# A three-layer graph kernel: strips stored by piece, dense passes spread over fewer turns, chunk updates given turns of their own

## What was changed

1. `strip_dram` is laid out by pass and piece. A store of a strip writes 14 runs of 896 bytes per partition where it wrote one run of 12,544 bytes; a load of a piece reads one run of 14,336 bytes per partition where it read 16 runs of 896 bytes.
2. The 392 items are placed in the slots up to turn 59 where they went up to turn 63. The four passes are complete at the start of turns 42, 48, 54 and 60 where it was 43, 50, 57 and 64.
3. The chunks of the dense part (0 to 7) get a turn of their own where one is free before turn 63. Before, the updates stood as turn: chunks, 40: 8; 43: 1, 9; 45: 10; 46: 11; 48: 12; 50: 2, 3, 13; 52: 14; 54: 15; 55: 16; 57: 4, 5, 17; 58: 18; 60: 19; 61: 20; 63: 21; 64: 0, 6, 7, 22; 65: 23; 66: 24. With the change they stand 40: 8; 42: 1; 43: 9; 45: 10; 46: 11; 48: 12; 49: 2; 50: 13; 51: 3; 52: 14; 54: 15; 55: 16; 56: 4; 57: 17; 58: 18; 59: 5; 60: 6, 7, 19; 61: 20; 62: 0; 63: 21; 64: 22; 65: 23; 66: 24.

```diff
@@ -189,7 +189,7 @@
     first_slot = first_dense * TURN_GROUPS + 1
-    until_slot = (turns - 3) * TURN_GROUPS
+    until_slot = (turns - 7) * TURN_GROUPS
@@ -203,6 +203,14 @@
     ready_at = [pass_end[pass_of[c]] if c < dense_chunks else turn_end[c + 1] for c in plain]
+    taken = set(ready_at[dense_chunks:])
+    for p in range(passes_of):
+        for c in plain[:dense_chunks]:
+            if pass_of[c] == p:
+                free = [i for i in range(ready_at[c], turns - 3) if i not in taken]
+                if free:
+                    ready_at[c] = free[0]
+                    taken.add(free[0])
     dense_order = sorted(plain, key=lambda c: (ready_at[c], c))
@@ -227,7 +235,7 @@
-    strip_dram = nc.dram_tensor("strip_dram", (strips, P, src_blocks, STRIP), BF16, kind="Internal").ap()
+    strip_dram = nc.dram_tensor("strip_dram", (passes_of, pieces, P, PASS_STRIPS, PIECE * STRIP), BF16, kind="Internal").ap()
@@ -1131,6 +1139,11 @@
+        def store_strip(act, q, s):
+
+            to = strip_dram[s // PASS_STRIPS, :, :, s % PASS_STRIPS, :].rearrange("n p w -> p n w")
+            act.dma_start(to, strip_buf[:, q, :, :].rearrange("p (n c) w -> p n (c w)", c=PIECE)).then_inc(strip_stored[q], 16)
+
@@ -1145,12 +1158,10 @@
                 if j == MANY_BANDS:
                     gate(act, (rest_made, typed_rest_made + 2 * MANY_BANDS))
-                    act.dma_start(strip_dram[rest_strip].rearrange("p c w -> p (c w)"),
-                                  strip_buf[:, 1, :, :].rearrange("p c w -> p (c w)")).then_inc(strip_stored[1], 16)
+                    store_strip(act, 1, rest_strip)
                 if at == STRIP - BAND:
                     gate(act, (build_out, typed_out + 2 * (j + 1) + 1))
-                    act.dma_start(strip_dram[k].rearrange("p c w -> p (c w)"),
-                                  strip_buf[:, q, :, :].rearrange("p c w -> p (c w)")).then_inc(strip_stored[q], 16)
+                    store_strip(act, q, k)
@@ -1234,10 +1245,8 @@
-            ns, c0 = PASS_STRIPS, n * PIECE
-            sp.dma_start(strip_in[:, q, 0:ns, :, :].rearrange("p s c w -> p s (c w)"),
-                         strip_dram[p * PASS_STRIPS:p * PASS_STRIPS + ns, :, c0:c0 + PIECE, :].rearrange(
-                             "s p c w -> p s (c w)")).then_inc(piece_in[q], 16)
+            sp.dma_start(strip_in[:, q, :, :, :].rearrange("p s c w -> p (s c w)"),
+                         strip_dram[p, n].rearrange("p s w -> p (s w)")).then_inc(piece_in[q], 16)
```

## The program it belongs to

```python
# twice: messages by edge type, summed at dst, then a GRU cell
trans = jnp.einsum('nh,tdh->tnd', h, edge_W[l])
agg = jax.ops.segment_sum(trans[edge_type, src], dst, num_segments=num_nodes)
h = relu(_gru_cell(agg, h, ...))
# then, after a residual and a layernorm, three convolutions
def conv(x, W, R, act):
    h = x @ W
    msg = h[row] * norm[:, None]
    agg = jax.ops.segment_sum(msg, col, num_segments=n)
    if R is not None:
        agg = agg + x @ R
    return relu(agg) if act else agg
```

## The kernel as it stood

| | us |
|---|---|
| median of 3 runs | 7347.91 (7333.47 to 7351.36) |
| the profiled execution, its own time | 7332.77 |
| its span in the profile | 7331.0 |
| PE busy in the span | 5697.0 (78%) |
| GpSimd (POOL) busy | 5123.0 (70%) |
| VectorE (DVE) busy | 3452.4 (47%) |
| first and last start of a dense matmul (L1277) | 4530.5 and 7249.9 |
| DMA queue q1 from 4500 us on | 442741 packets, 489.12 MB, 54.9% of 16 engines |

### One profiled run, no edit

How to read it: one execution, slowest core, us unless ns; L and a number is a source line. 1 busy time by engine, 2 the same in 40 slices (tenths; PEclk the granted TensorE clock), 3 DMA queues, 4 the chain that set the end, 5 groups by cost and what they waited for, 6 DMA issues and landing times. The chain is left out here.

```text
span 7331.0 us, 94495 instructions
## 1 busy us (share of the span) xinstructions
PE 5697.0 (78%) x28295; PEld 3425.9 (47%) x28295; DVE 3452.4 (47%) x11822; ACT 1087.4 (15%) x2147; POOL 5123.0 (70%) x5102
## 2 busy tenths in 40 slices
PE   8767677777778777666777777898878888788887
PEld 4334444444444455444444444454545555445554
DVE  2477556666666411566766763223332323323334
ACT  5222111122222200122222221000000000000000
POOL 0577777777776577777777665776657766677776
PEclk9888788888989788788888887999979989889997
DMA  7433222333334355233333334787757777577775
GB/s 256 147 116 110 79 90 89 107 124 117 122 129 136 133 170 181 89 112 113 122 119 116 121 118 146 219 260 238 233 180 227 240 230 231 178 223 243 231 241 162
DMA packets 770762, 1191.00 MB, mean 162 GB/s; under 512 B 102560, under 2 KB 590175, under 8 KB 762055
## 3 DMA queue, kind: packets, MB, share of 16 engines
q1 hardware_dynamic: 565799, 719.69, 30.1%
q0 software_dynamic: 162688, 333.51, 16.4%
q10 hardware_dynamic: 41760, 131.67, 4.8%
HBM read 854.40 MB, written 330.06 MB: 162 GB/s over the span
## 5 line engine op out<-in xcount | busy, mean ns | idle before, releaser
L1361 POOL DMA_INDIRECT rows<-type_table,idx x2984 | 3101.0, 1039 | 1127.4 <-issue 904.0
L1361 POOL DMA_INDIRECT rows<-conv_table,idx x2100 | 1998.8, 952 | 853.1 <-issue 607.5
L829 PE MATMUL bank<-onehot,rows 128*128 128x128 f32 x10168 | 1690.6, 307 | 774.5 <-DMA rows<-type_table,idx 395.1
L829 PEld LDWEIGHTS bank<-onehot,rows 128*128 128x128 f32 x10168 | 1476.8, 212 | 999.0 <-DMA rows<-type_table,idx 446.2
L1277 PE MATMUL bank<-sums 128*128 128x512 bf16 x7056 | 1667.9, 390 | 18.6 <-DVE sums L1299 10.5
L868 DVE TENSOR_TENSOR sums<-sums,bank 128x128 f32 x1271 | 362.7, 285 | 2418.8 <-PE bank L829 2348.0
L1034 PE MATMUL bank<-sums 128*128 128x392 bf16 x3838 | 947.1, 361 | 269.5 <-ACT sums L1144 191.3
L1277 PEld LDWEIGHTS bank<-sums 128*128 128x128 bf16 x7056 | 707.5, 101 | 795.9 <-issue 95.0
L1064 DVE TENSOR_SCALAR sums<-sums 128x784 bf16<-128x784 f16 x1919 | 826.4, 431 | 0.6 <-issue 0.2
L1144 ACT CAST sums<-bank 128x392 bf16<-128x392 f32 x1008 | 440.4, 489 | 1748.7 <-PE bank L1034 1746.7
L1034 PEld LDWEIGHTS bank<-sums 128*128 128x128 bf16 x3838 | 354.5, 104 | 720.6 <-DVE sums L1064 386.1
(11 more groups left out here) (208 smaller groups left out, 3377.1 us busy)
## 6 DMA issues: line engine op xcount, KB each, us to landing
sums<-strip_dram SPq DMA_DIRECT2D x168, 1792.0 KB
sums<-split_dram SPq DMA_DIRECT2D x156, 672.0 KB
strip_dram<-sums ACTq DMA_DIRECT2D x64, 1568.0 KB
type_table<-nodes_region SPq DMA_DIRECT2D x194, 512.0 KB, 2.7
rows<-type_table,idx POOLq DMA_INDIRECT x2984
rows<-conv_table,idx POOLq DMA_INDIRECT x2100
typed_dram<-nodes_region ACTq DMA_DIRECT2D x18, 1568.0 KB
nodes_region<-typed_dram SPq DMA_DIRECT2D x28, 1008.0 KB
```

Source lines behind the costliest of these rows:

```text
L829: mm = pe.matmul(bank[:, g % 2, 0:WINDOW], rows[:, k, :], onehot[:, g % 2, t, :], start=(t == 0), stop=(t == GROUP - 1))
L1361: pool.indirect_dma_start(rows[:, k, :], None, gathered[number], bass.IndirectOffsetOnAxis(ap=idx[:, at:at + 1], axis=0)).then_inc(row_lan ...
```

## A guess before measuring

TensorE was to bound each convolution phase over turns 36 to 58, then GpSimd's leftover gathers: 968 us against 950, 54 us more over three phases, less 15 us for load runs; 7385 us, 8 times in 10 between 7300 and 7450.

## On the chip

About level: a run takes 0.38% more time than it did.

The changed kernel takes 7368.4 us (median of 20 runs, 7339.95 to 7398.19) beside 7342.29 us (7318.47 to 7358.31, 20 runs) for the kernel before in the same session: ratio 1.0038, 95% interval 1.0027 to 1.0049. It is slower by 26 us.

A forecast was written before the change was run, and what follows sets the result against it.

The forecast's parts named there:

- GpSimd 1.25 us a gather, TensorE 32.5 us a turn with its updates, so TensorE sets the pace for turns 36 to 58, about 780 us.: Convolution phase, dense part: packed items and 0.7 updates a turn lift TensorE to 32.5 us, above GpSimd's 29.9; about 780 us.
- Then 128 gathers, 160 us, and 28 us of updates and barrier.: End of a convolution phase: GpSimd still issues 128 gathers, 160 us, then 28 us of last updates and barrier; phase 968 us.
- The kernel before: 875 us and 75 us.: Same count for a phase of the kernel before: 875 us to the end of dense passes, 75 us of bursts, 950.
- Times three, 54 us.: All three convolution phases lose alike: about 18 us more a phase, 54 us in all.
- 15 us off for the larger load runs.: Piece loads: larger load runs save 15 us, since DMA is 0.85 busy but rarely waited for.
- The strip stores cost next to nothing.: Phases that store the strips: scattered stores cost next to nothing, as the DMA is free there.
- The other side: an update that costs TensorE only 5 us.: Convolution phases: spread updates cost TensorE only 5 us; a phase about 925 us, the whole 7290; any faster result had 0.28.

## Review

### Why the time ended where it did, and why the prediction was nearly right

**The main cause.** The kernel became 26 us slower because dense work placed beside fewer gathers leaves GpSimd with gathers to issue alone. A turn is 24 gathers of 128 rows each, a dense item is six matmuls. A convolution phase is 700 gathers of 1.25 us on GpSimd, 875 us, and 392 dense items on TensorE that run beside them. The 24 row buffers, one turn of gathers, are the most by which GpSimd can be ahead of TensorE. The change put the same dense work beside fewer gathers. TensorE then had more work per turn than GpSimd and set the pace, so that at the end of the dense part GpSimd had 127 gathers left instead of 39, and had to issue them with no dense work of TensorE's to run beside. In phase 1 the dense part, from the phase's first gather to the last dense matmul, became 92 us shorter (869.5 to 777.1 us) and the rest, up to the next phase's first gather, 107 us longer (87.2 to 194.2). This is shown by moving only the turn up to which the passes are spread, everything else as in the change (the free turns that the chunk updates find move along with it), phase 1 each time:

| spread up to turn | dense part, us | gathers left | rest, us | phase, us | kernel against before |
|---|---|---|---|---|---|
| 63 | 845.3 | 36 | 87.3 | 932.6 | 0.9946 |
| 61 | 809.0 | 81 | 132.5 | 941.5 | 0.9960 |
| 59 (the change) | 777.1 | 127 | 194.2 | 971.3 | 1.0038 |
| 55 | 736.9 | 224 | 302.6 | 1039.5 | 1.0292 |

From 59 to 55 the dense part wins 40 us and the rest loses 108.

**The turns of their own were a gain**, about 0.6%: with them, and the passes spread as before, the kernel took 0.9946 of the time before, while the strip layout alone was 1.0008 (0.9992 to 1.0024). With packed passes they were worth 1.0%: without them the kernel took 1.0139, with them 1.0038. They save the waits for state loads that come when several chunks are updated one after another (105.6 us over the three phases before, 26.9 with the change). The packing costs 0.9% with the turns of their own (0.9946 to 1.0038) and 1.3% without (1.0008 to 1.0139), so it ate the gain and more.

**Point by point.** The forecast was 7385 us, 37 us above the 7347.9 us known then; measured are 7368.4 us, 26 us above 7342.3. The mechanism is as forecast. That the size came out so near is in part luck, as three of these points show.
- *GpSimd 1.25 us a gather, TensorE 32.5 us a turn with its updates, so TensorE sets the pace for turns 36 to 58, about 780 us.* The mechanism is right and the 777.1 us measured are near, but the terms do not give 780: turns 36 to 58 are 23, and 23 times 32.5 is 748 us. (780 would be 24 such turns; the 875 us of the kernel before would be its 27 turns at 24 us and 0.7 updates of 12 us, every update priced as one in a burst.) With 748 the sum is 936 us a phase, less than the 950 counted for the kernel before, so the sign of the forecast hangs on 32 us for which no reason is given. Two terms were missing. The first dense matmul starts 15.6 us after the first gather. The other 761.5 us are 33.4 us a turn (137 groups of four tiles, 22.8 turns), not 32.5: an update holds the dense matmuls up by the 6 to 7 us forecast, and then they start slowly. In the chain of phase 1, 18 dense matmuls take 3.88 us; behind an update, in 14 places, they take 4.3 to 5.9, together 16 us more. One such place (chain: start us, us, what), and the stretches before and behind the update (columns as below, the clock third from the end):

```profile
5112.94 3.88 PE bank L1286 x18
...
5124.67 5.81 PE bank L1286 x18
```

```profile
5112.90:5117.70 4.80, 4.80 (x23) 2.32 (x21) 0.29 (x1) 0.00 (x0) 3.58 (x5) 1.00 0.90 341
5124.60:5131.00 6.40, 6.40 (x26) 2.93 (x25) 1.10 (x5) 0.00 (x0) 3.78 (x4) 0.70 0.52 151
```

The granted clock is 1.00 of full speed before the update and 0.70 behind it. In between TensorE waited for VectorE twice, 0.87 and 2.53 us.
- *Then 128 gathers, 160 us, and 28 us of updates and barrier.* Right in kind: 127 gathers, 194 us where 188 were counted. The gathers take 159 us. GpSimd waits for TensorE three times, 16.5 us, the longest 10.7 us behind the burst of three updates at turn 60; the count left this out. The last updates and the barrier take 20 us, not 28.
- *The kernel before: 875 us and 75 us.* Measured 869.5 and 87.2, so the second of the two was 12 us short. The difference of a phase, forecast at 18 us, was 14.6 in phase 1 and 20.9 in phase 2.
- *Times three, 54 us.* This step failed. The third phase went from 906.1 to 903.8 us. Its updates are lighter (no root term, no next table, no split), so TensorE keeps up with GpSimd even with packed passes: the gathers waited for TensorE 8.2 us in that phase with the change and 10.9 before, where phase 1 shows 89.7. The last phase of the changed kernel in two stretches, cut at the end of the last dense matmul (columns: stretch, its length, busy us and instructions of PE, PEld, DVE, ACT and POOL, clock, DMA share, GB/s):

```profile
6462.60:7175.70 713.10, 663.22 (x3576) 383.98 (x3576) 221.37 (x920) 4.16 (x14) 540.66 (x566) 0.98 0.75 262
7175.70:7366.40 190.70, 100.52 (x373) 77.31 (x372) 89.14 (x360) 3.45 (x12) 128.24 (x134) 0.58 0.28 73
```

566 gathers in 713 us are 1.26 us each, and before it was 654 in 826, the same: GpSimd hardly stops in either kernel. So the dense part became 112 us shorter (825.6 to 713.1) and the rest 110 us longer (80.5 to 190.7), while GpSimd's 700 gathers set the length of the phase as before. With the passes packed to turn 55 this phase too becomes TensorE's: the gathers wait 82.3 us for it, and the phase takes 969.4 us.
- *15 us off for the larger load runs.* Not borne out with the old placing: there the layout alone gave 1.0008 (0.9992 to 1.0024). With packed passes it stays open: the old layout took 1.0060 and the new one 1.0038, some 16 us, with intervals that overlap. Two phases of 18 us are 36 us without this credit and 21 with it, against 26 in the medians and 35 in the profiles. So 18 us for a third phase that lost nothing and 15 us of credit nearly cancelled, and the forecast of 37 us was nearer than its terms.
- *The strip stores cost next to nothing.* Consistent: the first convolution gather starts at 4515.4 us before, 4517.7 with the change and 4504.3 with the layout alone, so one cannot tell a cost from the scatter between runs.
- *The other side: an update that costs TensorE only 5 us.* It did not come about: with the slow start behind it an update cost more than the 6 to 7 us, not less.

Of the larger load runs, two facts. They cut the packets of the load queue from 442,741 to 120,702 after 4500 us, and its share of the DMA engines from 54.9% to 47.2%, for the same 489 MB. The Trainium skill (DMA: Bandwidth & Descriptors, "Why small descriptors are slow (HBM only)") gives each packet a fixed overhead of about three cycles and each operation 32 bytes of descriptor data; an estimate by that page for runs of 896 bytes, 28 beats of 32 bytes, is some 13% of the strips' engine time. The trace agrees in direction and shows more: the queue's time fell by 201 us of 16 engines' span (54.9% of 2831 less 47.2% of 2866), about a fifth if the strips took it in proportion to their bytes. No gain in the kernel's time could be told from the scatter, and there was little to win: the dense matmuls waited 3.4 us for pieces in phase 1 before, and 3.1 after.

The Trainium skill (Perfetto Trace Analysis, "Optimization Strategy" under "Identifying Performance Opportunities") says that where the most contended engine changes over time, interleaving the regimes may help. The four rows of the table above agree below turn 61: the time rises as the same two kinds of work are pulled apart (61 and 63 cannot be told apart, 0.9960 and 0.9946).

Open: whether the new layout wins 0.1 or 0.2% when TensorE has the pace (1.0038 with it, 1.0060 without, intervals overlapping); and whether another way to keep GpSimd ahead, such as more row buffers, would make the packing pay. That was not tried.

### What to carry to other kernels

When two engines run side by side with a short buffer between them, work out for each stretch which one has more to do per step, and how much the other will have left at the end: the total is the pace-setter's stretch plus the other's remainder. Filler work of one engine is best spread over all the steps of the other, and finishing it early buys nothing if the other then runs alone. Do the sum phase by phase, since phases of the same shape can have a different limit, and time bundled edits apart: here a gain of 0.6% was hidden by a loss of 0.9%. Multiply the terms out before you trust a sum that comes out near: here one stretch was 32 us longer than its terms gave.

### What the runs showed of the hardware

- The granted TensorE clock was higher where the dense work was packed: 0.92 of full speed in the dense part of phase 1 before, 0.95 with the change. In the rest, where TensorE does tiles as they land, it was 0.63 (the mean of stretches at 1.2 and at 2.4 GHz). There the two matmuls of one gathered tile take 0.80 us, where the eight of a whole group take 1.05 between dense items. TensorE's busy time rose from 46.8 us in the 87 us rest before to 117 us in the 194 us rest after. That cost little: it waited 49 times for a landing in the 190 us from 5300 us on, 25.3 us in all, and the gathers waited for it 16.5 us (PE in order of time: start us, us, line, operation, idle before and what ended it):

```profile
5399.13 0.80 PE L837 MATMUL bank<-onehot,rows 128*128 128x128 f32 x2 [0.50 <-DMA rows<-conv_table,idx]
5400.30 0.80 PE L837 MATMUL bank<-onehot,rows 128*128 128x128 f32 x2 [0.37 <-DMA rows<-conv_table,idx]
```

- After an update of one chunk the clock was low for a few microseconds: 0.70 over the 6.4 us from 5124.6 us on, and 18 dense matmuls took 5.81 us where they take 3.88 at 1.00.
- The cost of a gather on GpSimd did not depend on how busy the DMA engines were: 0.95 us and 0.30 to the next one, with a DMA share of 0.85 in mid-phase of the kernel before and of 0.36 in the rest of phase 1 with the change.
